# Masking the scores with two sets of matmuls instead of three, and moving five small pieces of work

### Which function is being tuned?

```python
h = tok(x, ...)                         # patches: layernorm, projection, layernorm, position
h = concatenate([h, txt], axis=1)       # 16 x 114 x 256
h = h + attn(layernorm(h), ...)         # causal
h = h + ffn(layernorm(h), ...)          # 8 experts, weighted

# attn
k_eff = (W_dq.T @ W_uq.T @ W_uk).reshape(nh, hs, n_kvl)
v_eff = transpose((W_uv.T @ W_o.T).reshape(n_kvl, nh, hs), (1, 0, 2))
c_kv  = x @ W_dkv.T
q     = (x @ W_dq.T @ W_uq.T).reshape(B, T, nh, hs)
attn  = einsum('bqhl,bkl->bhqk', q_lat, c_kv) / sqrt(hs)      # q_lat from q and k_eff
attn  = softmax(where(tril, attn, -inf))
y     = attn @ c_kv @ v_eff

# ffn
out = einsum('bte,betd->btd', weights, (silu(x @ Wg) * (x @ Wu)) @ Wd)
```

### Which lines change?

The scores no longer take the four wide matmuls against `later`. Their sixteen narrow ones use a new selector, `unit_s`, and a widened mask (one more `affine_select` on `triangle[0]`), so that they block the later strips too, and the first four of them start the accumulation. `unit_s` is made of one more memset on GpSimd and eight more copies on ScalarE; `later_raw`, its four memsets, its transpose and its copy are gone. GpSimd's subtractions for the first low parts of the attention weights wait for the second z. The first keys go to two PSUM banks, one copied by ScalarE, the other by VectorE. The transposes of the last patches stand behind the first queries' and keys' projections instead of ahead of them, and their copy behind the first keys'. In the experts, the high and low parts of weights 6 and 7 and the low part of weight 5 are made one expert later.

```diff
         causal = sb(upto_attention, "causal", [128, STRIP], BF16)
         causal_t = sb(upto_attention, "causal_t", [128, STRIP], BF16)
         unit = sb(upto_attention, "unit", [128, 7 * STRIP], BF16)
-        later = sb(upto_attention, "later", [128, T], F32R)
+        unit_s = sb(upto_attention, "unit_s", [128, 7 * STRIP], BF16)
         column = sb(upto_attention, "column", [128, 2 * PT + 6])
         halves = sb(upto_attention, "halves", [128, 2])
         keys = sb(upto_attention, "keys", [128, T], F32R)
...
             pool.affine_select(out=triangle[1][:, :], in_=triangle[1][:, :], compare_op=ALU.is_ge, fill=MASKED,
                                base=0, pattern=[[1, 128]], channel_multiplier=-1).then_inc(ident_ready, 1)
             pool.memset(unit[:, :], 0.0).then_inc(unit_set, 1)
+            pool.memset(unit_s[:, :], 0.0).then_inc(unit_set, 1)
+            pool.wait_ge(ident_ready, 3)
+            pool.affine_select(out=triangle[0][:, :].rearrange("p (a k) -> p a k", k=STRIP),
+                               in_=triangle[0][:, :].rearrange("p (a k) -> p a k", k=STRIP),
+                               compare_op=ALU.is_ge, fill=MASKED, base=STRIP - 2, pattern=[[STRIP, NB], [0, STRIP]],
+                               channel_multiplier=-1).then_inc(ident_ready, 1)
             blocks = Steps(pool, blocks_set)
-            blocks(pool.memset(keys_raw[:, :], 0.0))
-            blocks.then(pool.memset(later_raw[:, :], 0.0))
+            blocks.then(pool.memset(keys_raw[:, :], 0.0))
             blocks.then(pool.memset(by_strip(keys_raw[:, :])[:, :, 0:NB], 1.0))
             for r in range(BLOCKS - 1):
                 at = NB * (r + 1)
                 first = STRIP * (r + 1)
                 blocks.then(pool.memset(by_strip(keys_raw[first:min(first + STRIP, T), :])[:, :, NB:at + NB], BLOCKED))
-                blocks.then(pool.memset(by_strip(later_raw[0:first, :])[:, :, at:at + 1], -1.0))
             scaling = Steps(pool, pool_step)
             scaling.then(pool.memset(power[:, :], -0.5))
 
...
             pool.wait_ge(posb_ready, 1)
             embeddings(0)
             pool.wait_ge(attw3_hi, 3)
+            pool.wait_ge(z_ready, 2)
             pool.tensor_tensor(attw_l[:, 0:2 * C], raw[:, 0:2 * C], attw_h[:, 0:2 * C].bitcast(F32),
                                ALU.subtract).then_inc(attw_ready, 1)
             for a in range(2):
...
                     pool.tensor_tensor(hf[m][:, :], sg[m][:, :], wu[m][:, :], ALU.mult).then_inc(hf_ready, 1)
                 if n == 0:
                     scales(10)
-                if n in (0, 2, 4):
+                if n in (1, 3, 5):
                     weights_low(5 + n // 2)
 
 
...
                 after(act, zg_ready, t - 1)
                 norm(zn[t % 2][0:w, :], z[0:w, t, :], rstd, offset, Z_COL[t]).then_inc(zn_ready, 1)
 
-            act.wait_ge(ident_ready, 3)
-            act.wait_ge(unit_set, 1)
+            act.wait_ge(ident_ready, 4)
+            act.wait_ge(unit_set, 2)
             for i in range(NB):
                 act.copy(unit[strip(i), 3 * STRIP:4 * STRIP], ident[strip(i), strip(i)]).then_inc(unit_set, 1)
+                act.copy(unit_s[strip(i), 3 * STRIP:4 * STRIP - 1],
+                         ident[strip(i), STRIP * i:STRIP * (i + 1) - 1]).then_inc(unit_set, 1)
+                act.copy(unit_s[strip(i), 0:3 * STRIP],
+                         ident[strip(i), STRIP * (i + 1) - 1:STRIP * (i + 1)].to_broadcast([STRIP, 3 * STRIP])).then_inc(unit_set, 1)
                 act.copy(causal[strip(i), :], triangle[0][strip(i), strip(i)]).then_inc(unit_set, 1)
                 act.copy(causal_t[strip(i), :], triangle[1][strip(i), strip(i)]).then_inc(unit_set, 1)
             act.wait_ge(mean_ready, 1)
...
             patches_out(1)
             act.wait_ge(blocks_ps, 1)
             act.copy(keys[:, :], trans[:, 0:T]).then_inc(blocks_ready, 1)
-            act.copy(later[:, :], trans[:, T:2 * T]).then_inc(blocks_ready, 1)
             act.wait_ge(attw_in, 16)
             act.copy(attw_h[:, 0:2 * C], raw[:, 0:2 * C]).then_inc(attw3_hi, 1)
             for a in range(2):
...
                 after(act, st_ps, 2 * g - 2)
                 if g == 0:
                     act.wait_ge(halves_set, 2)
+                    for a in range(2):
+                        act.activation(head_keys[0][:, a, 0, :], proj_b[:, 0:TG], ACT.Identity,
+                                       scale=halves[:, a:a + 1]).then_inc(first_keys, 1)
+                    return
                 for a in range(2):
                     act.activation(head_keys[g % 2][:, a, :, :], two_tiles(qk_bank(1)), ACT.Identity,
                                    scale=halves[:, a:a + 1]).then_inc(keys_ready, 1)
...
             patches_out(4)
             high_x(0)
             high_latents(0)
+            keys_out(0)
             patches_out(5)
-            keys_out(0)
             normalised(1)
             embeddings_normalised(2)
             high_x(1)
...
                 if n == 8:
                     logits_out(3)
                 hidden_high(n)
-                if n in (0, 2, 4):
+                if n in (0, 3, 5):
                     weights_high(5 + n // 2)
                 if n == 1:
                     act.wait_ge(scales_ready, 11)
...
             low_latents(0)
             embedded(3)
             queries_out(0)
+            dve.wait_ge(halves_set, 2)
+            dve.wait_ge(qk_ps, 2)
+            for a in range(2):
+                dve.tensor_scalar(head_keys[0][:, a, 1, :], trans[:, TG:2 * TG], halves[:, a:a + 1], None,
+                                  ALU.mult).then_inc(first_keys, 1)
             embedding_moments(3)
             embedded(4)
             patch_moments(5)
...
             def key_weights():
 
                 pe.wait_ge(attw_in, 16)
-                pe.wait_ge(blocks_ready, 2)
+                pe.wait_ge(blocks_ready, 1)
                 for m in range(KT):
                     last = pe.matmul(trans[:, m * C:(m + 1) * C], raw_uqT[:, m * 128:(m + 1) * 128],
                                      raw_dq, start=True, stop=True)
...
             MOST, REST = range(0, 4), range(4, PT)
 
             pe.wait_ge(ident_ready, 1)
-            pe.wait_ge(blocks_set, 3 + 2 * (BLOCKS - 1))
-            pe.transpose(trans[:, 0:T], keys_raw[:, :], ident[0:T, 0:T])
-            pe.transpose(trans[:, T:2 * T], later_raw[:, :], ident[0:T, 0:T]).then_inc(blocks_ps, 1)
+            pe.wait_ge(blocks_set, 2 + (BLOCKS - 1))
+            pe.transpose(trans[:, 0:T], keys_raw[:, :], ident[0:T, 0:T]).then_inc(blocks_ps, 1)
             patch_transposes(0)
             weight_row(psY, PT, brow_ps)
             embed(0)
...
             def tokens_transposed(g):
                 pe.wait_ge(xn_ready, 2 * g + 2)
                 if g == 1:
-                    pe.wait_ge(keys_ready, 2)
+                    pe.wait_ge(first_keys, 4)
                 else:
                     after(pe, mdiag_ready, 2 * g - 2)
                 for m in range(2):
...
                         pe.wait_ge(lg_ready, 1)
                 else:
                     after(pe, v_ready, g)
+                if g == 0 and s == 1:
+                    pe.wait_ge(xl_ready, 1)
                 for k in range(2):
                     at = (AQ, AK)[s] + k * 128
-                    last = three_pass(pe, qk_bank(s)[:, k * TG:(k + 1) * TG], attw_h[:, at:at + 128], attw_l[:, at:at + 128],
+                    ps = trans if g == 0 and s == 1 and k == 1 else qk_bank(s)
+                    last = three_pass(pe, ps[:, k * TG:(k + 1) * TG], attw_h[:, at:at + 128], attw_l[:, at:at + 128],
                                       cdh[g % 2][:, 1 - s, :], cdl[g % 2][:, 1 - s, :], True, True)
                 last.then_inc(qk_ps, 1)
 
             def project_v(g):
-                pe.wait_ge(keys_ready, 2 * g + 2)
+                pe.wait_ge(keys_ready, 2 * g) if g else pe.wait_ge(first_keys, 4)
                 if g == 0:
                     pe.wait_ge(xl_ready, 2)
                 if g == G - 3:
...
                 m = n % 2
                 return head_keys[(n // 2) % 2][strip(i), :, t, m * T:(m + 1) * T]
 
-            def triangles(mask):
+            def triangles(select, mask, first):
 
                 for a in range(BLOCKS):
                     w = min(STRIP, T - STRIP * a)
                     for i in range(NB):
                         pe.matmul(bank(i)[0:T, 0:TC].rearrange("p (j k) -> p j k", j=NB)[:, :, STRIP * a:STRIP * a + w],
-                                  unit[strip(i), (BLOCKS - 1 - a) * STRIP:(BLOCKS - 1 - a) * STRIP + T],
+                                  select[strip(i), (BLOCKS - 1 - a) * STRIP:(BLOCKS - 1 - a) * STRIP + T],
                                   mask[strip(i), 0:w].unsqueeze(1).to_broadcast([STRIP, NB, w]),
-                                  start=False, stop=False, skip_group_check=True)
+                                  start=(first and a == 0), stop=False, skip_group_check=True)
 
```

(17 more changed lines are left out.)

### What did one profiled run look like?

The page is one execution under the profiler, slowest core; times in us unless marked ns, Lnnn a source line. Parts: engine busy times, 40 slices in busy tenths (PEclk is TensorE's granted clock), DMA queues, the critical chain, the costliest instruction groups (busy, mean ns, idle before and its releaser), DMA issues.

```text
span 423.6 us, 9195 instructions
## 1 busy us (share of the span) xinstructions
PE 392.6 (93%) x3677; PEld 341.1 (81%) x3677; DVE 243.8 (58%) x534; ACT 185.7 (44%) x311; POOL 153.6 (36%) x220
## 2 busy tenths in 40 slices
PE   3988998999998779989999999999999999999993
PEld 2876777777787667979999899989999999999982
DVE  4788777777767783445873255663434434444352
ACT  5334436757756545458533364232323223222230
POOL 3272214465254313655632142333323333233330
PEclk9999999999999999989999999999999999999998
DMA  7740000020221122133002112012221101122001
GB/s 204 227 148 24 13 3 23 7 77 3 76 77 34 46 76 49 44 96 99 23 22 47 24 43 68 24 23 49 37 66 31 44 24 43 25 66 46 22 1 44
DMA packets 14210, 22.21 MB, mean 52 GB/s; under 512 B 1887, under 2 KB 12331, under 8 KB 14040
## 3 DMA queue, kind: packets, MB, share of 16 engines
q1 hardware_dynamic: 14168, 21.63, 18.7%
HBM read 19.09 MB, written 1.93 MB: 50 GB/s over the span
## 4 chain that ended last, share of the span: by engine, by line
PE 72%; DVE 10%; ACT 6%; issue 3%; POOL 3%; DMA 2%; SPq 1%; POOLq 0%; DVEq 0%; ACTq 0%
PE ring L89 12%; PE ring L90 11%; PE ring L91 11%; PE proj_a L89 4%; PE proj_a L90 4%; PE proj_a L91 4%; ACT probs L764 4%; PE trans L89 3%; PE trans L91 3%; PE trans L90 3%; PE ring L1555 3%; PE psY L1568 2%; DMA praw<-in_patches 2%; DVE mx L1075 2%; PE ring L1525 2%
## 5 line engine op out<-in xcount | busy, mean ns | idle before, releaser
L657 POOL TENSOR_TENSOR hf<-sg,wu 128x456 f32<-128x456 f32 x64 | 74.6, 1171 | 147.4 <-DVE wu L1297 107.2
L89 PE MATMUL ring<-x2h,expert_w_hi 128*128 128x456 f32 x252 | 93.1, 369 | 0.0
L90 PE MATMUL ring<-x2h,expert_w_lo 128*128 128x456 f32 x252 | 92.8, 368 | 0.0
L91 PE MATMUL ring<-x2l,expert_w_hi 128*128 128x456 f32 x252 | 92.3, 366 | 0.0
L1297 DVE TENSOR_TENSOR wu<-ring,wb 128x456 f32<-128x456 f32 x63 | 39.4, 631 | 83.8 <-PE ring L91 77.3
L880 ACT ACTIVATE sg<-ring 128x456 f32<-128x456 f32 x63 | 34.6, 551 | 108.6 <-PE ring L91 108.6
L1304 DVE TENSOR_TENSOR hl<-hf,hh 128x456 fp32r<-128x456 f32 x64 | 53.4, 839 | 28.1 <-ACT hh L887 26.0
L887 ACT CAST hh<-hf 128x456 fp32r<-128x456 f32 x64 | 36.2, 572 | 37.5 <-POOL hf L657 37.3
L89 PEld LDWEIGHTS ring<-x2h,expert_w_hi 128*128 128x128 f32 x252 | 47.3, 188 | 4.8
L91 PEld LDWEIGHTS ring<-x2l,expert_w_hi 128*128 128x128 f32 x252 | 47.3, 188 | 4.8
L90 PEld LDWEIGHTS ring<-x2h,expert_w_lo 128*128 128x128 f32 x252 | 47.3, 188 | 4.4
(11 more groups left out here) (255 smaller groups left out, 700.9 us busy)
## 6 DMA issues: line engine op xcount, KB each, us to landing
wb<-routing_rows SPq DMA_DIRECT2D x32, 228.0 KB, 3.1
stage<-in_expert_weights SPq DMA_DIRECT2D x8, 768.0 KB, 4.3
out_tokens<-res SPq DMA_DIRECT2D x8, 228.0 KB
praw<-in_patches SPq DMA_DIRECT2D x5, 324.0 KB
h<-in_txt SPq DMA_DIRECT2D x2, 616.0 KB
raw<-in_attn_weights SPq DMA_DIRECT2D x1, 1024.0 KB, 13.3
wproj<-in_W_proj SPq DMA_DIRECT2D x1, 768.0 KB, 6.8
h<-emb SPq DMA_DIRECT2D x16, 36.0 KB
```

The lines of the kernel that those rows point to most:

```text
L89: pe.matmul(out, whi, xhi, start=first, stop=False)
L90: pe.matmul(out, wlo, xhi, start=False, stop=False)
L91: return pe.matmul(out, whi, xlo, start=False, stop=last)
L657: pool.tensor_tensor(hf[m][:, :], sg[m][:, :], wu[m][:, :], ALU.mult).then_inc(hf_ready, 1)
```

### How fast was the old version?

| | before |
|---|---|
| median of 3 runs | 426.18 us (425.85 to 426.76) |
| profiled execution, its own time | 425.33 us |
| profiled execution, span | 423.6 us |
| TensorE busy | 392.6 us, 93% |
| VectorE busy | 243.8 us, 58% |
| ScalarE busy | 185.7 us, 44% |
| GpSimd busy | 153.6 us, 36% |
| TensorE's share of the chain that ended last | 72% |
| VectorE's, ScalarE's, GpSimd's share of that chain | 10%, 6%, 3% |

### What happened to the run time?

Run time went down by 0.54%.

| | before | after |
|---|---|---|
| median, 20 runs each | 425.91 us (424.10 to 427.22) | 423.46 us (421.45 to 427.66) |
| ratio | | 0.9946 (95% interval 0.9930 to 0.9962) |
| profiled execution, its own time | 425.33 us | 423.14 us |
| profiled execution, span | 423.6 us | 421.4 us |
| TensorE busy | 392.6 us | 387.5 us |

By the ratio the change is worth 2.3 us (1.6 to 3.0). The following answers the earlier trace rows: TensorE's timeline after, the same image's scores.

A forecast was written before the change was run, and what follows sets the result against it. TensorE was taken to bound the kernel. Attention -2.8, experts -1.7 and start +0.9 summed to -3.6 us, shaded to -3.2, giving 423.0 us, range 420.6 to 425.6.

The forecast's parts named there:

- The rest of its sum: Outside the attention: experts 1.7 us faster, start 0.9 us slower, whole sum shaded from -3.6 to -3.2 us.
- Attention: Scores, per image: without four matmuls against `later`, ten to twelve heads win 0.25 us each, 2.5 to 3 us.
- Experts: Three GpSimd subtractions (3.79 us) go behind the second expert's products, so TensorE's longest wait for `hl`, 1.7 us, goes.
- later experts have room: In the experts: the subtractions moved behind the second expert's products fit into later experts; no size given.
- Start: Up to the first maximum: eight more ScalarE copies delay the first z about 1.3 us, partly repaid; 0.9 us slower.
- The other two terms of the start: Start: a 2.25 us shift falls to about a quarter; the first keys' 1.17 us on ScalarE is halved, VectorE taking half.
- The first keys' second half: Start: VectorE, which must reach the first maximum, takes the other half of the first keys' 1.17 us copy.

The follow-up runs named there:

- the five moves alone: Kernel before plus moved low parts, first keys on two engines, last patches and expert weights' parts later, old masks kept: median 426.78 us, ratio 1.0007.

### Why was the prediction right?

423.0 us was forecast and 423.46 measured. The main cause of the measured gain is the four wide matmuls per image that the scores no longer take. With the new masks alone the kernel took 0.9962 of the time before (0.9943 to 0.9982), with the five moves alone 1.0007 (0.9982 to 1.0032). The forecast had the attention right. The rest of its sum did not come out: it took 3.2 us off 426.18, while the ratio gives 2.3 us (1.6 to 3.0) off a kernel that measured 425.91 over 20 runs. That the time came within 0.5 us is in part luck.

The granted clock of each run says more. In the traces, an execution has a mean of 0.996 or more where TensorE's clock does not fall before the last matmul, 0.992 or 0.993 where it falls once, and 0.987 or 0.988 where it falls twice. Among the runs at 0.995 or more the median is 423.3 us for the whole change (14 of 20 runs), 423.2 with the masks alone (one run of 12) and 423.3 with the masks and only the moves at the start (3 of 12). The kernel before, measured beside the last two, has 425.9 (23 of 35). With the moves alone it is 426.3 (8 of 12), and 426.25 for the kernel before beside it (11 of 17). So as far as these few runs show, the masks carry the whole gain where the clock does not fall. Why 11 of 12 runs with the masks alone lie under 0.995, and only 12 of 35 of the kernel before, stays open.

**Attention: forecast 2.5 to 3 us, measured 2.2 to 2.55.** The step was 0.25 us in ten to twelve heads. The trace after has 0.26 us less between the first mask matmul and the first product with the keys (0.50 to 0.24). The starts of the sixteen row maxima, one per image, show where that counts, worked out from the two traces: after minus before falls from +1.98 us at the third maximum to -0.56 at the fifteenth, by 0.2 to 0.3 us at eight images and 0.5 at one, and stays put at others. At three of those (the fifth, ninth and sixteenth) the chain that ended last before has VectorE's statistics or low parts right ahead of the maximum. 2.55 / 0.26 is about ten heads; that chain had passed through the wide matmuls ten times, once of these ahead of the first maximum. TensorE's waits for the exponential (4.0 us before, 4.3 after) do not absorb the gain, because they are waits for a link of the same loop: with scores that start their products 0.26 us sooner, the exponential comes sooner too.

**Experts: forecast 1.7 us, "later experts have room": the wait went, the room was not there.** The step that failed is the second half. TensorE's 1.7 us wait for `hl`, the low part of an expert's hidden values, is gone. But GpSimd's subtractions for weight 6 now run from 194.86 to 198.68, where VectorE works on the routing. VectorE's timeline there, after, and the same operations before:

```profile
...
194.52 0.35 DVE L1150 RECIPROCAL rt<-rt 114x32 f32<-114x32 f32 x1
194.91 1.28 DVE L1151 TENSOR_SCALAR rt<-rt 114x32 f32<-114x32 f32 x1
196.22 1.22 DVE L1152 SCALAR_TENSOR_TENSOR rt<-rt 114x32 f32<-114x32 f32 x1
197.37 0.17 DVE L1153 TENSOR_SCALAR rt<-rt 114x32 f32<-114x32 f32 x1
197.57 1.16 DVE L1154 SCALAR_TENSOR_TENSOR rt<-rt 114x32 f32<-114x32 f32 x1
198.76 1.17 DVE L1316 TENSOR_TENSOR wu<-ring,wb 128x456 f32<-128x456 f32 x2
...
```

```profile
...
198.37 0.18 DVE L1137 TENSOR_SCALAR rt<-rt 114x32 f32<-114x32 f32 x1
198.58 0.19 DVE L1138 SCALAR_TENSOR_TENSOR rt<-rt 114x32 f32<-114x32 f32 x1
198.69 0.17 DVE L1139 TENSOR_SCALAR rt<-rt 114x32 f32<-114x32 f32 x1
198.90 0.19 DVE L1140 SCALAR_TENSOR_TENSOR rt<-rt 114x32 f32<-114x32 f32 x1
...
```

Operations of 0.18 us take up to 1.28, each about as long as one of GpSimd's three subtractions (3.82 / 3). The same happens again beside the subtractions of weight 7, from 210.87. TensorE then waits 0.95 us for the routing weights and 0.37 for `wu`, 1.3 us of the 1.7 lost again. The Trainium skill, "SBUF — State Buffer", section "Who interferes with whom", says that VectorE and GpSimd share a pair of SBUF ports: a VectorE instruction with two inputs in SBUF contends there with a GpSimd instruction that reads SBUF, and one in a two-port mode contends with GpSimd too, where whoever issues first has the pair for its whole instruction and the other blocks. The trace agrees: 1.16 to 1.28 us instead of 0.18, beside subtractions of 1.27.

With the expert parts put back alone, the changed kernel took 0.9969 of the time before, against 0.9946 with them moved: about 1 us by the medians, with intervals that overlap. From the last maximum to the end it is 270.5 us before, 269.5 with the parts put back and 268.9 after. The first and second of these have the same wait of 1.7 us, but only before did the clock fall behind it. So the new places win 0.6 us between two traces without a fall. Where the clock fell behind the old wait, they win 1.6; where it fell behind the new waits, as in the trace of the moves alone (271.2 us), they lose 0.7. A gain of the forecast 1.7 us is not shown.

**Start: forecast 0.9 us slower; 2.0 in the pair of traces, 0.7 to 2.0 over the traces of the change.** The forecast put the first z (the first projected patches) 1.3 us later on account of eight small copies, and in the pair of traces that is what happened: behind the copies ScalarE centres the first patches at 7.62 us instead of 6.24, TensorE's row of matmuls with the projection weights starts at 9.95 instead of 8.65, and the z comes 1.34 us later. What the forecast left out are two further limits at the same place. The first is the load of these weights, which lands 5.5 to 8.1 us after its issue. Where it took 8.0 us, the row started at 9.82 with the copies moved behind it and at 9.81 without them (z at 17.23 and 17.18); where it took 5.5 to 7.8, the copies held the row at 9.75. So the copies cost 1.1 us at that row against the trace before, whose load took 6.8 us, and next to nothing where the load takes 8. The second is the moment at which the matmuls of the row go from 0.63 us each to 0.38: with the row at 9.75 us in four traces, it lasted 3.65 to 4.94 us and the z came at 16.22 to 17.39. The first maximum was 0.7 us later than before in the one of the traces with all the start's changes in which both came early, and 1.4 in another; the 2.0 of the pair also hold a wait of 0.72 us of VectorE for stored tokens. So the forecast of 0.9 lies inside the spread, and these traces cannot say it more exactly.

The other two terms of the start were right in kind. The shift fell from 2.25 to 0.48 us when GpSimd's subtractions were moved behind the second z; from the first z to the first normalised tokens it is 15.25 to 15.71 us in the kernels with that move and 16.06 and 16.09 in the two without. The first keys' second half cost VectorE what was feared: with all four copies on ScalarE, the first maximum came 10.59 us after the first normalised tokens instead of 11.47, and the kernel took 0.9922 of the time before (0.9906 to 0.9938), against 0.9946 (0.9930 to 0.9962) with the copy split. So one move won about 0.5 us and another lost 0.65. That is the likely reason why the moves together show nothing; no run adds either of the two alone to the kernel before.

### What carries over to other kernels?

In a loop in which TensorE, a reduction and an exponential follow one another, matmul time taken out ahead of the reduction counted here in nearly every head in which TensorE's scores set the pace, even where TensorE waited, since the wait was for a link of the same loop. Before a copy is split over two engines, see which of them has to reach the next step of the chain: here the free engine's 1.2 us was cheaper than 0.8 on the busy one. Where GpSimd's long subtractions are moved, look at what VectorE does at the new place, and not only whether GpSimd has time there. Before a late start is put down to one piece of work, look for others that end at nearly the same time: here eight copies and a load did, and taking away the copies showed nothing while the load was late.

### What did the runs show of the hardware?

A wait of 1.70 us of TensorE was followed by matmuls at the lower clock (0.38 us apart instead of 0.20; granted clock 0.95 from 165 to 200 us) in two traces and by matmuls at the full clock in a third, with the same program around it. In the kernel with the moves alone the matmuls were 0.38 us apart behind waits of 1.6 and 0.4 us. Near the end of the attention TensorE waits 1.4 to 1.6 us for the last maximum in all eight traces, and a stretch at a granted clock of 0.50 follows in two of them. Such a stretch cost 1.27 us between two maxima. A short stall can so cost nearly its length again, and whether it does differs from one trace to the next.

A 768 KB load issued at 1.67 us landed 5.5 to 8.1 us later over eight traces, and the twelve matmuls that need it lasted 3.65 to 4.94 us in four traces that started them at the same time. Two traces of two kernels can therefore differ by over a microsecond at the start for no reason in the kernels; a comparison of a start needs a pair that agrees in both.

Several of VectorE's operations of 114 partitions by 32 elements, 0.18 us each elsewhere, took 1.16 to 1.33 us beside GpSimd's subtractions of 1.27 us.
